# The first stage of a four-layer graph kernel written anew: two halves of each buffer, zero rows in chunks, weights split inside the stage

**Trace summary.** How to read it: one execution, slowest core, us unless ns; L and a number is a source line. 1 busy time by engine, 2 the same in 40 slices (tenths; PEclk the granted TensorE clock), 3 DMA queues, 4 the chain that set the end, 5 groups by cost and what they waited for, 6 DMA issues and landing times. The chain is left out here.

```text
span 7014.3 us, 108904 instructions
## 1 busy us (share of the span) xinstructions
PE 5160.4 (74%) x24068; PEld 4065.9 (58%) x24069; DVE 3460.1 (49%) x9360; ACT 2004.5 (29%) x3543; POOL 4160.1 (59%) x4227
## 2 busy tenths in 40 slices
PE   3654899999998999989989555555555555445998
PEld 1222677777776777777767344444444344335998
DVE  4992445545554555455545323333333233686675
ACT  1211344444444444434435000000000000345665
POOL 1114765665665656656651677777777777564554
PEclk7876999999999999999999777777777877556999
DMA  6223444343443443434431444444444444563221
GB/s 242 95 79 101 102 100 104 97 106 95 101 105 98 102 105 97 105 98 101 107 93 48 130 136 137 136 136 136 137 138 137 134 138 137 153 166 109 81 65 40
DMA packets 455746, 793.84 MB, mean 113 GB/s; under 512 B 84562, under 2 KB 321556, under 8 KB 455564
## 3 DMA queue, kind: packets, MB, share of 16 engines
q0 software_dynamic: 212096, 505.03, 28.1%
q1 hardware_dynamic: 217843, 261.57, 11.7%
q10 hardware_dynamic: 25625, 25.60, 1.2%
HBM read 594.17 MB, written 199.97 MB: 113 GB/s over the span
## 5 line engine op out<-in xcount | busy, mean ns | idle before, releaser
L575 POOL DMA_INDIRECT b_rows<-kept_rows,b_index x1664 | 1737.6, 1044 | 1213.5 <-PE b_sum_ps L645 758.9
L1408 POOL DMA_INDIRECT c_rows<-rel_rows,c_index x1664 | 1581.8, 951 | 663.0 <-issue 488.9
L1433 PE MATMUL c_sum_ps<-c_rows,c_sel 128*128 128x256 f32 x3328 | 1188.0, 521 | 889.8 <-DMA c_rows<-rel_rows,c_index 717.1
L1433 PEld LDWEIGHTS c_sum_ps<-c_rows,c_sel 128*128 128x128 f32 x3328 | 828.6, 260 | 1242.4 <-issue 660.3
L645 PE MATMUL b_sum_ps<-b_rows,b_sel 128*128 128x257 f32 x3328 | 936.0, 427 | 349.4 <-DVE b_sel L692 196.3
L645 PEld LDWEIGHTS b_sum_ps<-b_rows,b_sel 128*128 128x128 f32 x3328 | 667.3, 210 | 584.2 <-DMA b_rows<-kept_rows,b_index 223.3
L1102 ACT ACTIVATE b_h_part<-b_h_ps,b_shift,b_g 128x500 fp32r<-128x500 f32 x800 | 613.9, 767 | 1102.9 <-PE b_h_ps L930 1102.9
L1246 DVE TENSOR_TENSOR b_h_part<-b_h_full,b_h_part 128x500 fp32r<-128x500 f32 x800 | 530.7, 677 | 437.7 <-ACT b_h_full L1102 437.1
L1474 DVE TENSOR_TENSOR c_win<-c_sum_ps,c_so_far 128x256 f32<-128x256 f32 x208 | 88.3, 424 | 1310.0 <-PE c_sum_ps L1433 1288.7
L962 PE MATMUL b_y_ps<-first_of_Wo,b_h_part 128*128 128x256 f32 x3200 | 647.4, 295 | 21.5 <-DVE b_h_part L1246 17.7
L1238 DVE SCALAR_TENSOR_TENSOR b_acc<-b_y_ps,b_gate,b_acc 125x256 f32 (+1 forms) x800 | 349.4, 479 | 630.8 <-PE b_y_ps L962 629.7
(11 more groups left out here) (243 smaller groups left out, 8153.4 us busy)
## 6 DMA issues: line engine op xcount, KB each, us to landing
sum<-b_win POOLq DMA_DIRECT2D x208, 128.5 KB
b_rows<-kept_rows,b_index POOLq DMA_INDIRECT x1664, 2.8
c_rows<-rel_rows,c_index POOLq DMA_INDIRECT x1664, 2.8
c_so_far<-sum SPq DMA_DIRECT2D x208, 128.0 KB, 2.3
sum<-c_win SPq DMA_DIRECT2D x208, 128.0 KB
expert_rows<-a_zeros SPq DMA_DIRECT2D x1, 16640.0 KB
f_w<-in_L_ffn_w POOLq DMA_DIRECT2D x16, 1024.0 KB, 8.4
f_rows<-expert_rows SPq DMA_DIRECT2D x49, 260.0 KB, 2.8
```

The lines of the kernel that those rows point to most:

```text
L575: nc.gpsimd.indirect_dma_start(out=rows[:, j, 0:D], out_offset=None, in_=table, in_offset=bass.IndirectOffsetOnAxis(ap=index[:, parity, j: ...
L1408: nc.gpsimd.indirect_dma_start(out=rows[:, r, j, :], out_offset=None, in_=M["rel"], in_offset=bass.IndirectOffsetOnAxis(ap=index[:, r, j:j ...
L1433: nc.tensor.matmul(sum_ps[:, r % 2, 0:D], sel[:, r % 2, j, :], rows[:, r, j, :], start=j == 0, stop=j == CH - 1).then_inc(rows_used, 1)
```

**Old kernel.**

| what | value |
|---|---|
| timed, median of 3 runs | 7032.12 us (7032.05 to 7040.75) |
| the profiled execution's own time | 7015.82 us |
| span of the profile | 7014.3 us |
| TensorE (PE) busy over the span | 5160.4 us (74%) |
| VectorE (DVE) busy | 3460.1 us (49%) |
| GpSimd (POOL) busy | 4160.1 us (59%) |
| ScalarE (ACT) busy | 2004.5 us (29%) |
| mean granted TensorE clock | 0.85 |

**Computes.**

```python
n  = _layernorm(x)                      # 12500 x 256
h_self  = n @ W_self                    # kept as x + h_self ("xs")
h_sparse = _maxk(n @ W_neigh, 32)       # the 32 largest of each row, others 0 ("kept_rows")
x = x + h_self + segment_sum(h_sparse[src], dst) / max(deg, 1)
x = x + L0_ffn(_layernorm(x))           # 8 dense experts, weights W1, W2, Wo (8 x 256 x 256 each)
x = x + L1_gnn(_layernorm(x), edge_weight)
x = x + L1_ffn(_layernorm(x))           # 8 experts, capacity 1954 rows each
```

**Modification.** The first stage keeps two halves of `x`, `h`, `left`, `kept` and of the means, and its loops run over two groups at a time, in three loops of eight groups. SyncE loads x for groups 0 and 1 first, and writes the zeros in chunks of about 0.5 MB, two of them in each group. ScalarE normalises in place of VectorE. GpSimd masks the kept rows in place of VectorE, in two operations, and their stores are issued by SyncE. The weights of one expert of one matrix (128 x 512 values) are loaded and split in each of groups 1 to 24, by ScalarE and GpSimd; the block that split them is gone. The plan of the blocks has groups on partitions, and is worked out between the loops. The diff, cut to its core:

```diff
--- before.py
+++ after.py
...
-            raw = {"W1": raw_matrices("W1")}
-            S["experts_in"] = {name: sem(f"{name}_in") for name in W}
...
-            for name in ("W2", "Wo"):
-                raw[name] = raw_matrices(name)
-            split_weights(nc, A, S, sem, W, raw)
-            raw_life.close()
             if stop >= 2:
...
+        h = sb("a_h", [SUB, 2, PER, 2 * D])
+        left = sb("a_left", [SUB, 2, PER, D])
         top = sb("a_top", [SUB, PER, 8])
-        kept = sb("a_kept", [SUB, PER, D])
+        mask = sb("a_mask", [SUB, D])
+        kept = sb("a_kept", [SUB, 2, PER, D])
...
+        def each_group(engine, m, body, apart_from_last=None):
+            HALF = E0 // 2
+            ends_here = apart_from_last is not None and m == len(names) - 1
+            with engine.Fori(m * HALF, (m + 1) * HALF - (1 if ends_here else 0)) as two:
+                body(two * 2 + 1, 1)
+                body(two * 2 + 2, 0)
+            if ends_here:
+                body(G - 2, 1)
+                apart_from_last(G - 1, 0)
...
                 for j in range(PER):
-                    sp.dma_start(x[:, 0, j, :], x_t[j]).then_inc(x_in[j], 16)
+                    sp.dma_start(x[:, 0, j, :], x_t[j]).then_inc(x_in[0][j], 16)
                 sp.dma_start(w[:, :, :], A["w_first"].rearrange("(k p) n -> p k n", p=128)).then_inc(consts_in, 16)
+                sp.dma_start(dst_i[:, :], A["dst"]).then_inc(edges_in, 16)
+                for j in range(PER):
+                    sp.dma_start(x[:, 1, j, :], x_t[PER + j]).then_inc(x_in[1][j], 16)
                 sp.dma_start(T["src"][:, :], A["src"]).then_inc(edges_in, 16)
-                sp.dma_start(dst_i[:, :], A["dst"]).then_inc(edges_in, 16)
                 sp.wait_ge(set_up, 4)
-                n = zero_rows(sp, M["sum0"], zeros, zeroed)
-                n += zero_rows(sp, M["buf"], zeros, zeroed)
-                n += zero_rows(sp, M["sum1"][P.nodes:P.nodes + WIN, :], zeros, zeroed)
+                def zero_sums(g):
+                    rows = M["sum0"][bass.ds(g * GRP, GRP) if not isinstance(g, int) else slice(g * GRP, g * GRP + GRP), :]
+                    sp.dma_start(rows.rearrange("(p j) c -> p (j c)", j=PER), zeros[0:SUB, 0:PER * (D + 1)]).then_inc(zeroed, 16)
+                def zero_slots(n):
+                    rows = M["buf"][bass.ds(n * ZERO, ZERO) if not isinstance(n, int) else slice(n * ZERO, n * ZERO + ZERO), :]
+                    sp.dma_start(rows.rearrange("(p j) c -> p (j c)", j=4), zeros[:, :]).then_inc(zeroed, 16)
                 def store_xs(t, j):
                     apart(sp, x_free, t + 2 * PER + 1, S["started"])
                     sp.dma_start(tile_of(xs_t, t), xs[:, j, :]).then_inc(xs_out[j], 16)
-                def load_and_store(first, end):
-                    with sp.Fori(first, end) as g:
-                        for j in range(PER):
-                            apart(sp, x_in[j], g * 16, S["started"])
-                            apart(sp, x_free, g * PER + (j + 1), S["started"])
-                            sp.dma_start(slot_of(x, g, j), tile_of(x_t, g * PER + j)).then_inc(x_in[j], 16)
-                        for j in range(PER):
-                            store_xs(g * PER + (j - PER), j)
-                load_and_store(1, 3)
-                load_matrices(sp, A, S, "W1", raw)
-                if G > 3:
-                    load_and_store(3, G)
+                def store_kept(n, t, j):
+                    apart(sp, kept_done, t + 1, S["started"])
+                    sp.dma_start(tile_of(kept_t, t), kept[:, n, j, :]).then_inc(kept_out[n][j], 16)
+                def load_raw(g, m):
+                    apart(sp, rest_done, g, S["started"])
+                    sp.dma_start(raw[:, :, :], A[f"L0_ffn_{names[m]}"][bass.ds(expert_of(g, m), 1), :, :].rearrange("e (k p) n -> p (e k) n", p=128)).then_inc(raw_in, 16)
+                def load_x(g, n):
+                    for j in range(PER):
+                        apart(sp, x_in[n][j], (g - n) * 8, S["started"])
+                        apart(sp, x_free, g * PER + (j + 1), S["started"])
+                        sp.dma_start(x[:, n, j, :], tile_of(x_t, g * PER + j)).then_inc(x_in[n][j], 16)
+                def group(g, n, m, more):
+                    load_raw(g, m)
+                    for j in range(PER):
+                        store_xs(g * PER + (j - PER), j)
+                    if more:
+                        load_x(g + 1, 1 - n)
+                    zero_sums(g)
+                    zero_slots(g)
+                    for j in range(PER):
+                        store_kept(1 - n, g * PER + (j - PER), j)
+                sp.sem_inc(rest_done, 1)
...
+                for m in range(len(names)):
+                    each_group(sp, m, lambda g, n: group(g, n, m, True), lambda g, n: group(g, n, m, False))
+                zero_sums(0)
+                zero_slots(0)
+                for n in range(G, zero_chunks):
+                    zero_slots(n)
+                for rows in (M["sum0"][P.nodes:P.nodes + WIN, :], M["sum1"][P.nodes:P.nodes + WIN, :]):
+                    sp.dma_start(rows, zeros[:, 0:rows.shape[1]]).then_inc(zeroed, 16)
...
+                def deviation(g, n):
                     act.wait_ge(mv_done, g * PER + PER)
-                    nc.scalar.activation(dev[:, :], mv[:, :, 1], ACT.Sqrt, bias=eps[0:SUB, :]).then_inc(dev_done, 1)
+                    nc.scalar.activation(dev[:, :], mv[:, n, :, 1], ACT.Sqrt, bias=eps[0:SUB, :]).then_inc(dev_done, 1)
+                def group(g, n, m):
+                    first = isinstance(g, int)
+                    deviation(g, n)
+                    if not first:
+                        act.wait_ge(raw_in, g * 16)
+                        nc.scalar.activation(piece_of(W[names[m]][0], expert_of(g, m)), raw[:, :, :], ACT.Copy).then_inc(first_done, 1)
+                    act.wait_ge(tp_done, g * PER + PER)
+                    act.wait_ge(lower_done, g + 1)
+                    for j in range(PER):
+                        nc.scalar.activation(xn[:, j, :], x[:, n, j, :], ACT.Identity, bias=lower[:, j:j + 1], scale=rstd[:, j:j + 1]).then_inc(xn_done, 1)
...
-                            store_kept(g * PER + (j - PER), j)
-                            act.wait_ge(x_free, g * PER + (j + 1 + PER))
+                            apart(act, kept_done, at_least_zero(act, g * PER + (j + 1 - 2 * PER)), S["started"])
+                            act.wait_ge(x_free, g * PER + (j + 1))
...
+                def keep(g, n, j):
+                    apart(pool, left_done, replaced(g, j), S["started"])
+                    apart(pool, kept_done, g * PER + j, S["started"])
+                    nc.gpsimd.tensor_scalar(mask[:, :], left[:, n, j, :], GONE, None, ALU.is_equal).then_inc(mask_done, 1)
+                    apart(pool, mask_done, g * PER + (j + 1), S["started"])
+                    apart(pool, kept_out[n][j], (g - n) * 8, S["started"])
+                    nc.gpsimd.tensor_tensor(kept[:, n, j, :], mask[:, :], h[:, n, j, D:2 * D], ALU.mult).then_inc(kept_done, 1)
+                def add_self(g, n, j):
+                    pool.wait_ge(h_done, g * PER + j + 3)
+                    pool.wait_ge(xs_out[j], g * 16)
+                    nc.gpsimd.tensor_tensor(xs[:, j, :], x[:, n, j, :], h[:, n, j, 0:D], ALU.add).then_inc(x_free, 1)
+                def group(g, n, m):
+                    for j in range(PER):
+                        keep(g - 1, 1 - n, j)
+                        if j == 1:
+                            apart(pool, first_done, g, S["started"])
+                            nc.gpsimd.tensor_tensor(piece_of(W[names[m]][1], expert_of(g, m)), raw[:, :, :], piece_of(W[names[m]][0], expert_of(g, m)), ALU.subtract).then_inc(rest_done, 1)
+                        add_self(g, n, j)
+                for j in range(PER):
+                    add_self(0, 0, j)
                 pool.wait_ge(plan, 3)
                 nc.gpsimd.partition_all_reduce(over[:, :], least[:, :], 128, bass.bass_isa.ReduceOp.max).then_inc(reduced, 1)
-                with pool.Fori(0, G) as g:
-                    for j in range(PER):
-                        pool.wait_ge(h_done, g * PER + j + 3)
-                        pool.wait_ge(xs_out[j], g * 16)
-                        nc.gpsimd.tensor_tensor(xs[:, j, :], slot_of(x, g, j), h[:, j, 0:D], ALU.add).then_inc(x_free, 1)
+                for m in range(len(names)):
+                    each_group(pool, m, lambda g, n: group(g, n, m))
+                    if m == 0:
+                        pool.wait_ge(plan, PLANNED)
+                        nc.gpsimd.partition_all_reduce(all_needs[:, :], diagonal[:, :], 128, bass.bass_isa.ReduceOp.max).then_inc(reduced, 1)
...
-                        nc.vector.tensor_scalar(xn[:, j, :], slot_of(x, g, j), mv[:, j, 0:1], rstd[:, j:j + 1], ALU.subtract, ALU.mult).then_inc(xn_done, 1)
...
```

(87 more changed lines are left out.)

162 lines of the change are left out of this document (50 added, 112 removed).

**After the run.** The kernel now needs 0.5% less time.

| what | before | changed |
|---|---|---|
| timed, median of 4 runs | 7035.53 us (7032.05 to 7040.75) | 6991.02 us (6987.14 to 6993.54) |
| ratio to the kernel before, 95% interval | | 0.995 [0.993, 0.997] |
| span of the profile | 7014.3 us | 6985.6 us |
| first copy of edge indices of the dense layer | 549.73 us | 581.91 us |
| first copy of edge indices of the second layer's sum | 3880.56 us | 3858.22 us |

The changed kernel is 44.5 us faster. The profiled runs split the gain: the first stage, in which all of the change lies, ends **32.2 us later**, and the dense layer, whose code was not touched, takes **54.6 us less**. The rest gives 6.3 us. 32.2 - 54.6 - 6.3 = -28.7 us, the difference of the two spans.

A forecast was written before the change was run, and what follows sets the result against it. VectorE, busy 99.39 of 100 us, was taken to set the first stage's pace. Savings of 70, 40, 15 and 21 us, together 146, less 20 against, gave net 126: from 7032 to 6906 us, range 6868 to 6952.

The forecast's parts named there:

- the rest of the program only follows the stage, one for one: Whole program behind the first stage, which ends at 549.73 us: what the stage saves should reach the end in full.
- The wait for x at the start: Start of first stage: VectorE's 74.8 us wait for x behind the zeros shrinks by early loading and small pieces; 70 us saved.
- The group's 16.5 us to fall to 15: First-stage groups: VectorE gives away masking and normalising, so 24 groups save 1.6 us each, 40 us.
- the loop that the 15 us were taken from: Within a group: four ScalarE normalisations, TensorE's 10.8 us, a 0.6 us copy, then the next deviation; estimated 15 us.
- below 12 us a group: GpSimd's work in a first-stage group, at 0.73 us an operation, was claimed to stay under this.
- The prediction's own rival: First-stage groups: round trip through GpSimd's masking, SyncE's issues and x's load, 22 us each; end near 7078 us; slower 0.03.
- Starts of the loops and odds and ends: First stage: starts of new, longer loop bodies, last zeros and kept stores, and plan work inside it cost 20 us.
- The plan and the tail: First stage: three plan operations fall away and the rest moves between loops, 15 us; 21 of 25 us before dense layer go.

**Why the prediction was wrong, and right in direction only by luck.**

It forecast 6906 us, by a first stage 126 us shorter and all else unchanged. The kernel came to 6991.02 us. The first stage is 32.2 us longer, and the gain comes from a place that the prediction didn't look at. That the kernel became faster at all was luck: the part that was rewritten lost time.

**The main cause of the measured gain is where VectorE's code of the dense layer lies.** That layer's source is the same in both kernels, and it takes 3276.3 us in place of 3330.8. With 88 idle instructions of VectorE put ahead of it in the kernel before, and nothing of the change, it took 3282.6 us and the kernel 6964.85 us, ratio 0.9914 [0.9889, 0.9940]. With 168 put ahead of it in the changed kernel, so that the code lies as before modulo 256, it took 3334.6 us again and the kernel 7051.65 us. Both the gain and the loss could thus be made at will by code that does nothing. With the place held, the changed kernel's profiled span is the longer one, by 35.9 us at the old place (7050.2 and 7014.3) and by 22.5 at the new one (6985.6 and 6963.1). What shows in the traces is a stop of VectorE before it copies edge indices, for nothing that the profile names: 193.2 and 193.7 us in the two kernels with the old place, 165.2 and 165.3 us in the two with the new one, 28 us of the difference; the rest isn't told apart. The step that failed is the sentence that the rest of the program only follows the stage, one for one: the end of a stage moves, and so does the code behind it. The Trainium skill, in Runtime: NRT & Kernel Launch, section Instruction fetch mechanics, says that prefetch is purely sequential and that a taken branch to code outside the window of two pages has to fetch it first. The traces agree in kind. In the first stage one and the same loop body has fetches at its jumps back at one place and none at another. In the dense layer both kernels have some six fetches a group, at other moments, and what one costs at a given place was measured only as the whole.

**The wait for x at the start, 70 us: right.** The normalisation of the second group of rows, whose x had come behind the zeros, starts 72.6 us earlier.

**The group's 16.5 us to fall to 15, 40 us saved: wrong, and the largest miss.** The 23 distances from this second group's normalisation to the last one's grew by 117.4 us, to a mean of 21.6 us. Counting what each engine has to do in a group was right (VectorE fell from 99.39 to 69.49 us busy in the 100 us from 300 to 400), and no engine sets the pace now. Group to group, the pace is a ring of waits: the raw weights' trip to ScalarE 3.24 us, ScalarE, TensorE and the copy 6.78, to GpSimd 0.76, GpSimd's masking, x + h and split in series 8.36, and 1.14 back to SyncE, which issues the next weights only behind the last kept store; 20.28 us together. The failed step is the loop that the 15 us were taken from: it ran through ScalarE's normalisation, TensorE and a copy, and put GpSimd's work aside as below 12 us a group. That work is 10.5, but it stands in series with the rest and not beside it. The prediction's own rival, a round trip through GpSimd's masking and SyncE's list at 22 us a group, is what happened to the groups, at 21.6 us; the prediction gave a chance of 3% to the slower end that it leads to, and what kept the kernel from that end was the place of the dense code. The rival missed in which load closes the ring: the weights, not x.

How firm the parts of that are: with the weights loaded a group ahead the dense layer began 23.9 us earlier, which shows that the ring was the limit. With the zeros taken out of the groups in the changed kernel, the distances of the first and third eight groups stayed at 19 to 21 us (502.4 in place of 516.0 us for all 24), which rules out the zeros' transfers as the main cause. With all loads first, weights ahead and no zeros, a group still took 18.4 us, by another ring through the xs stores of 18.62 us. With the zeros moved to ScalarE's queue the stage became 27.2 us longer. Each mending let the next ring show. What the two rings that were followed have in common is SyncE's one list, in which it waits for GpSimd's last tile before it issues anything for the next group. That splitting this list would bring the groups to 15 us was not tried and stays open.

**Starts of the loops and odds and ends, 20 us against: a part of it was of another kind.** Nothing in the traces measures the 20 us as one term. In the second of the stage's three loops VectorE stood still for up to 10.8 us at each jump back, while instructions were fetched; with that loop's code moved by 32 instructions these fetches were gone and the stage ended 15.9 us earlier.

**The plan and the tail, 36 us saved: a third of it came.** From the last group's normalisation to the dense layer it is 12.6 us less. The split of the weights and the plan's long operations did go, but eight chunks of zeros (10.5 us of issue, from 548.22 us) and two more rows of them stand there ahead of the last xs and kept stores, which go out only at 561.33 and 566.88 us, and the dense layer starts only behind them.

The sum of the stage, forecast and measured: -70 and -72.6; -40 and +117.4; -36 and -12.6; +20, which has no line of its own in the trace; -126 and +32.2. Behind it, 0 and -60.9.

**What to carry to other kernels.**

Where work moves from one engine to another, write down the ring: which wait of the next group follows from which end of this one, through the engine that issues the transfers. A group's pace is the longest such ring, and busy times per engine don't show it. What an issuing engine waits for stands before everything behind it in its list.

A change of a few tenths of a per cent in a kernel with long loops isn't yet evidence for the change: compare the stages that it didn't touch, and shift the code behind it by idle instructions in both kernels. Here that shift alone was worth 0.86%, and the whole change 0.5%.

**What the runs showed of the hardware.**

- The place of a loop's code decides whether its turns cost fetches. With a body of 267 instructions on VectorE, two of three places ran without any past their first turns, and one had five fetches of 8192 bytes a turn and stood for up to 10.8 us. Moving VectorE's code of the dense layer by 168 instructions changed that layer by 58.3 us, and by 88 instructions by 48.2 us. The Trainium skill, in Runtime: NRT & Kernel Launch, section Instruction fetch mechanics, puts the refill at blocks of 16 KiB and the cost of crossing such a boundary as mostly hidden; here the packets were 8192 bytes each, and at the jump back, where that section expects a stall if the target lies outside the window, 10.8 us weren't hidden.
- The four tiles of x of one group, 125 KB each in rows of 1 KB, came in some 1.08 us apart (VectorE's statistics at 415.65, 416.75, 417.78 and 418.88 us in the changed kernel). With the 1 MB of zeros of each group issued on a second queue, and loads of x and weights ahead of all stores in both kernels, the longest wait for the store of xs went from 10.5 to 17.9 us.
- TensorE's granted clock was lower where it had less work: 0.81 in the 100 us from 300 to 400 at 64.72 us busy, 0.72 at 51.25 (both are means between its two levels, 1.2 and 2.4 GHz). The matmul of 128 x 512 went from 726 to 744 ns in the mean of the first 520 us, which is 0.3 us over the 16 of a group, so the clock is a small part of the ring.
